# The last stage's programs placed in the block of the second cross attention

### What does this kernel compute?

```python
x = _layernorm(x + _L1_xattn_ref(x, ctx_4096, mask, Wq, Wk, Wv, Wo, q_norm_w, k_norm_w))  # 32 heads, 8 KV heads, HD 128
x = _layernorm(x + _L1_ffn_ref(x, W, b, A, B, router_W, router_b))
return x

def _L1_ffn_ref(x, W, b, A, B, router_W, router_b):      # E = 8, R = 16, SCALING = 2
    q = x[:, 107:-1, :].mean(axis=1)
    routing = softmax(q @ router_W.T + router_b)
    base = x @ W.T + b
    t = einsum('bsd,erd->bser', x, A)
    return base + einsum('bser,eor,be->bso', t, B, routing) * SCALING
```

### Which lines change?

The function of the last stage becomes a class whose programs are appended to the five engine programs of the cross attention, in the same block. Its tiles lie in memory and banks that the cross attention has finished with, and it waits on that stage's semaphores for them. The router's sums over tokens are made batch by batch, on VectorE behind each batch's `xT` low part, and the residual additions of the bias on GpSimd behind each batch's root. On TensorE `base(4)` and the second low-rank product stand in front of the router logits.

```diff
 # cross1_stage, GpSimd, last units (u = t - 4)
                     if UNITS - B <= u:
                         batch_rstd(pool, m, n4, u % B)
+                        if u % B >= 2:
+                            last.residual(pool, u % B - 2)
 # VectorE
                     if u >= UNITS - B:
                         batch_low(dve, m, n4, u % B, kt[:, :])
+                        if u % B:
+                            last.query(dve, u % B - 1)
 # TensorE, behind the last transposes
                 turn_batch(UNITS - 1)
+                last.tensor(pe)
 # likewise at the ends of the other programs: last.sync, last.gpsimd, last.scalar, last.vector
...
-        retire()
-        with nc.Block() as block:
...
-            def _(pool):
-                for b in range(B):
-                    pool.tensor_tensor(m.xtok[:, b, :], m.xtok[:, b, :], m.late.bias, ALU.add).then_inc(s["res"], 1)
-                for b in range(B):
-                    batch_rstd(pool, m, n5, b)
+    def residual(self, pool, b):
+        if b == 0:
+            pool.wait_ge(self.x["ld_c"], 80)
+        pool.wait_ge(self.n4["turned"], b + 1)
+        pool.tensor_tensor(m.xtok[:, b, :], m.xtok[:, b, :], m.late.bias, ALU.add).then_inc(s["res"], 1)
+
+    def gpsimd(self, pool):
+        self.residual(pool, B - 2)
+        self.residual(pool, B - 1)
+        for b in range(B):
+            batch_rstd(pool, m, n5, b)
...
-                low_rank(0)
-                pe.wait_ge(s["q"], 1)
-                for c in range(KC):
-                    last = pe.matmul(small[0:B, 0:E_], q[:, c, :], m.late.r_w[:, c, :], start=c == 0, stop=c == KC - 1)
-                last.then_inc(s["logits"], 1)
-                low_rank(1)
-                pe.wait_ge(s["wide"], 1)
-                pe.matmul(turned, wide[:, :, :].rearrange("b e r -> b (e r)"), m.ident[0:B, 0:B], start=True, stop=True).then_inc(s["wide_T"], 1)
-                base(EARLY)
+        pe.wait_ge(self.x["pr_lo"], self.units)
+        low_rank(0)
+        pe.wait_ge(self.x["out_lo"], self.units)
+        base(self.EARLY)
+        pe.wait_ge(self.n4["lo"], B)
+        low_rank(1)
+        pe.wait_ge(s["q"], 1)
+        pe.wait_ge(self.x["add"], self.units)
+        pe.wait_ge(self.x["ld_kv"], self.ld_kv)
+        for c in range(KC):
+            last = pe.matmul(self.small[0:B, 0:E_], self.q[:, c, :], m.late.r_w[:, c, :], start=c == 0, stop=c == KC - 1)
+        last.then_inc(s["logits"], 1)
+        pe.wait_ge(s["wide"], 1)
+        pe.matmul(self.turned, self.wide.rearrange("b e r -> b (e r)"), m.ident[0:B, 0:B], start=True, stop=True).then_inc(s["wide_T"], 1)
                 for b in range(EARLY):
                     adapted(b)
...
-                for src, dst in ((m.xT_hi, q_hi), (m.xT_lo, q_lo)):
-                    ch.step(dve.tensor_reduce(dst[:, :, :].rearrange("p c b -> p (c b)"),
-                                              raw(src[:, :, :]).rearrange("p c (b s) -> p (c b) s", s=S)[:, :, Q_FIRST:Q_END], AX, ALU.add))
+    def query(self, dve, b):
+        if b == 0:
+            dve.wait_ge(self.x["split_q"], self.split_q)
+        dve.wait_ge(self.n4["lo"], b + 1)
+        for src, dst in ((m.xT_hi, self.q_hi), (m.xT_lo, self.q_lo)):
+            dve.tensor_reduce(dst[:, :, b], raw(src[:, :, b * P + Q_FIRST:b * P + Q_END]), AX, ALU.add).then_inc(s["q_part"], 1)
+
+    def vector(self, dve):
+        self.query(dve, B - 1)
+        dve.wait_ge(s["q_part"], 2 * B)
 # then the steps of before: q, logits, softmax, wide, route, t, t_lo, and for each batch add, shift, statistics
```

More of the change, by code:

```diff
@@ L1301, in cross1_stage @@
         n3 = norm_sems(sem, "n3c")
+        last = Last(m, io, sem, s, n4, (kt, turn, mixed, rows), UNITS, PIECES_Q * G, 32 * G)
         retire()
@@ L1329, in _ @@
                         sp.dma_start(m.late.bias, io["f_b"].partition_broadcast(P)).then_inc(s["ld_c"], 16)
-                        sp.wait_ge(s["ld_c"], 80)
                         break
@@ L1340, in _ @@
                     sp.dma_start(raw_o[:, :, :], wo[g, :, :, :]).then_inc(s["ld_o"], 16)
+                last.sync(sp)
             @block.gpsimd
@@ L1413, in _ @@
                         roots(t)
+                last.gpsimd(pool)
             @block.tensor
@@ L1600, in _ @@
                         for h in range(Q):
-                            last = act.activation(prob[:, u % 2, h, :], prob[:, u % 2, h, :], ACT.Exp, bias=peak[:, u % 2, h:h + 1],
+                            last_exp = act.activation(prob[:, u % 2, h, :], prob[:, u % 2, h, :], ACT.Exp, bias=peak[:, u % 2, h:h + 1],
                                                   accum_out=total[:, u % 2, h:h + 1])
-                        last.then_inc(s["exp"], 1)
+                        last_exp.then_inc(s["exp"], 1)
+                last.scalar(act)
             @block.vector
@@ L1689, in _ @@
                                           raw(out_hi[:, u % 2, :, :]).rearrange("p h n -> p (h n)"), ALU.subtract).then_inc(s["out_lo"], 1)
+                last.vector(dve)
 INNER = 1792
@@ L2478 @@
 Q_FIRST, Q_END = 107, S - 1
[L2481 to L2506, removed]
-        retire()
-        with nc.Block() as block:
-            @block.sync
-            def _(sp):
-                for b in range(B):
[L2513 to L2517, removed]
-            def _(pool):
-                for b in range(B):
-                    pool.tensor_tensor(m.xtok[:, b, :], m.xtok[:, b, :], m.late.bias, ALU.add).then_inc(s["res"], 1)
-                for b in range(B):
-                    batch_rstd(pool, m, n5, b)
[L2524 to L2528, removed]
-                    for c in range(KC):
[L2530 to L2541, removed]
-                low_rank(0)
-                pe.wait_ge(s["q"], 1)
-                for c in range(KC):
-                    last = pe.matmul(small[0:B, 0:E_], q[:, c, :], m.late.r_w[:, c, :], start=c == 0, stop=c == KC - 1)
-                last.then_inc(s["logits"], 1)
-                low_rank(1)
-                pe.wait_ge(s["wide"], 1)
-                pe.matmul(turned, wide[:, :, :].rearrange("b e r -> b (e r)"), m.ident[0:B, 0:B], start=True, stop=True).then_inc(s["wide_T"], 1)
-                base(EARLY)
[L2552 to L2574, removed]
-                for src, dst in ((m.xT_hi, q_hi), (m.xT_lo, q_lo)):
-                    ch.step(dve.tensor_reduce(dst[:, :, :].rearrange("p c b -> p (c b)"),
-                                              raw(src[:, :, :]).rearrange("p c (b s) -> p (c b) s", s=S)[:, :, Q_FIRST:Q_END], AX, ALU.add))
[L2579 to L2587, removed]
-                dve.wait_ge(s["wide_T"], 1)
-                ch.step(dve.tensor_copy(route[:, :], turned))
-                for n in range(2):
-                    bs = slice(4 * n, 4 * n + 4)
-                    dve.wait_ge(s["low"], n + 1)
-                    dve.tensor_tensor(t[:, bs, :], low[n][:, :].rearrange("p (b s) -> p b s", b=4), bc(route[:, bs], 2, [P, 4, S]),
-                                      ALU.mult).then_inc(s["t"], 1)
-                for n in range(2):
-                    bs = slice(4 * n, 4 * n + 4)
-                    dve.wait_ge(s["t_hi"], n + 1)
-                    dve.tensor_tensor(t_lo[:, bs, :], t[:, bs, :], raw(t_hi[:, bs, :]), ALU.subtract).then_inc(s["t_lo"], 1)
-                def shifted(b):
-                    dve.wait_ge(n5["rstd"], b + 1)
-                    dve.tensor_scalar(shift[:, b:b + 1], m.meanvar[:, b, 0:1], m.rstd[:, b:b + 1], -1.0, ALU.mult, ALU.mult).then_inc(s["shift"], 1)
-                for b in range(B):
-                    dve.wait_ge(s["rows"], b + 1)
-                    dve.wait_ge(s["res"], b + 1)
-                    dve.tensor_tensor(m.xtok[:, b, :], m.xtok[:, b, :], rows[b % len(rows)][:, :], ALU.add).then_inc(s["add"], 1)
-                    if b:
-                        shifted(b - 1)
-                    dve.wait_ge(s["add"], b + 1)
-                    batch_stats(dve, m, n5, b)
-                shifted(B - 1)
@@ L2615, with __init__, small, sync @@
-STAGES = (hydra_stage, cross0_stage, ffn0_stage, self_stage, cross1_stage, lora_stage)
+class Last:
+    def __init__(self, m, io, sem, x, n4, banks, units, split_q, ld_kv):
+        self.m, self.io, self.x, self.n4, self.units, self.split_q, self.ld_kv = m, io, x, n4, units, split_q, ld_kv
+        kt, turn, mixed, rows = banks
+        self.EARLY = 4
+        self.w_hi, self.w_lo = m.late.q_hi[:, 0, :, :], m.late.q_lo[:, 0, :, :]
+        self.a_hi, self.a_lo = m.late.kv_hi[:, 0, :, 0:P], m.late.kv_lo[:, 0, :, 0:P]
+        self.b_hi, self.b_lo = m.late.o_hi[:, 0, 0, :], m.late.o_lo[:, 0, 0, :]
+        spare = first_q(m).rearrange("p c n -> p (c n)")
+        self.t = spare[:, 0:B * S].rearrange("p (b s) -> p b s", b=B)
+        self.t_hi, self.t_lo = (x[:, 1, :, :].rearrange("p c (a s) -> p (c a) s", s=S) for x in (m.late.kv_hi, m.late.kv_lo))
+        taken = itertools.count(B * S, P)
+        def small(rows, n):
+            o = next(taken)
```

(114 more changed lines are left out.)

### What does the profiler show before the change?

The page is one execution under the profiler, slowest core; times in us unless marked ns, Lnnn a source line. Parts: engine busy times, 40 slices in busy tenths (PEclk is TensorE's granted clock), DMA queues, the critical chain, the costliest instruction groups (busy, mean ns, idle before and its releaser), DMA issues. The chain is left out here.

```text
span 1613.3 us, 29442 instructions
## 1 busy us (share of the span) xinstructions
PE 1546.1 (96%) x10964; PEld 1292.5 (80%) x10964; DVE 945.1 (59%) x1708; ACT 796.6 (49%) x2404; POOL 752.7 (47%) x615
## 2 busy tenths in 40 slices
PE   8999999999998999989999889999999999999997
PEld 5887988888876678777777678888888888888875
DVE  3968303333376888677766745555555555555656
ACT  3353325444443555437988645444455444554432
POOL 1303225444342898744433556555454555554413
PEclk9999999999999999999999999999999999999998
DMA  5010200010321354004001021010110110100001
GB/s 190 1 40 2 59 21 22 21 42 2 106 80 41 104 183 154 30 2 124 2 2 54 27 95 48 30 53 19 48 40 27 40 37 30 34 27 14 1 1 52
DMA packets 62258, 76.81 MB, mean 48 GB/s; under 512 B 12265, under 2 KB 41445, under 8 KB 62118
## 3 DMA queue, kind: packets, MB, share of 16 engines
q1 hardware_dynamic: 61798, 74.64, 14.6%
q0 software_dynamic: 320, 0.29, 0.2%
HBM read 72.82 MB, written 2.10 MB: 46 GB/s over the span
## 5 line engine op out<-in xcount | busy, mean ns | idle before, releaser
L1380 POOL TENSOR_TENSOR xa_rs<-xa_ms,minus_half 128x5 f32<-128x5 f32 x64 | 74.6, 1166 | 149.9 <-DVE xa_ms L1660 149.8
L1387 POOL TENSOR_TENSOR xa_prob<-xa_prob,xa_inv 128x512 f32<-128x512 f32 x64 | 66.6, 1040 | 139.8 <-DVE xa_inv L1627 139.8
L957 POOL TENSOR_TENSOR xa_prob<-xa_prob,xa_inv 128x1024 f32<-128x1024 f32 x32 | 61.3, 1917 | 139.8 <-DVE xa_inv L1249 139.8
L1655 DVE TENSOR_REDUCE xa_ssq<-pre 128x4 f32<-128x512 f32 x64 | 43.9, 686 | 131.9 <-ACT pre L1587 131.9
L1601 ACT ACTIVATE xa_prob<-xa_prob,xa_peak 128x128 f32<-128x128 f32 x256 | 99.8, 391 | 41.9 <-DVE xa_peak L1671 41.9
L109 PE MATMUL late_bank<-late_q_hi,xT_hi 128*128 128x512 f32 x284 | 117.7, 414 | 0.0
L1228 DVE TENSOR_REDUCE xa_peak<-xa_score 128x4 f32<-128x1024 f32 x32 | 39.1, 1223 | 132.8 <-PE xa_score L1046 132.8
L2005 DVE SCALAR_TENSOR_TENSOR ff_acc<-ff_ring,ff_sT,ff_acc 128x512 f32<-128x512 f32 x140 | 100.2, 747 | 24.9 <-ACT ff_acc L1958 16.0
L111 PE MATMUL late_bank<-late_q_lo,xT_hi 128*128 128x512 f32 x284 | 112.4, 396 | 0.0
L110 PE MATMUL late_bank<-late_q_hi,xT_lo 128*128 128x512 f32 x284 | 112.3, 395 | 0.0
L1587 ACT ACTIVATE pre<-late_bank 128x512 f32<-128x512 f32 x64 | 38.2, 597 | 140.4 <-PE late_bank L111 140.4
(11 more groups left out here) (461 smaller groups left out, 4992.3 us busy)
## 6 DMA issues: line engine op xcount, KB each, us to landing
pre<-in_wq SPq DMA_DIRECT2D x8, 1024.0 KB, 5.5
late_raw_o<-in_wo SPq DMA_DIRECT2D x8, 1024.0 KB, 5.3
pre<-in_wq SPq DMA_DIRECT2D x16, 192.0 KB, 3.4
pre<-in_wo SPq DMA_DIRECT2D x16, 192.0 KB, 3.9
ff_dn_q<-in_down_w SPq DMA_DIRECT2D x5, 512.0 KB, 3.8
ff_dn_z<-in_down_z SPq DMA_DIRECT2D x5, 512.0 KB, 5.5
ff_dn_s<-in_down_s SPq DMA_DIRECT2D x5, 512.0 KB, 6.6
pre<-in_xT SPq DMA_DIRECT2D x8, 256.0 KB, 5.9
```

Of the source, the lines that this page charges most:

```text
L957: pool.tensor_tensor(prob[:, t % 3, :, :], prob[:, t % 3, :, :], bc(inv[:, t % 3, :], 2, [P, Q, KEYS]), ALU.mult).then_inc(s["norm"], 1)
L1380: pool.tensor_tensor(rs[:, :], ms[:, :], m.minus_half[:, 0:Q + 1], ALU.pow).then_inc(s["rs"], 1)
L1387: pool.tensor_tensor(prob[:, u % 2, :, :], prob[:, u % 2, :, :], bc(inv[:, u % 2, :], 2, [P, Q, S]), ALU.mult).then_inc(s["norm"], 1)
L1655: dve.tensor_reduce(ssq[:, 0:Q], qn[:, :, :], AX, ALU.add).then_inc(s["ssq"], 1)
```

### How fast was the old version?

| what | value |
|---|---|
| time, median of 3 runs | 1612.35 us |
| profiled execution: time, span | 1615.1 us, 1613.3 us |
| TensorE matmul busy | 1546.1 us (96%) |
| VectorE busy | 945.1 us (59%) |
| ScalarE, GpSimd busy | 796.6 us (49%), 752.7 us (47%) |
| mean granted TensorE clock | 0.986 of full |

### What happened to the run time?

The edit hardly moved the run time (+0.33%).

The changed kernel takes 1619.01 us (median of 12 runs, 1616.64 to 1620.05); the kernel before 1613.95 us (median of 12, 1610.94 to 1615.38). The ratio is 1.0033, 95% interval 1.0025 to 1.0041: slower by 5.3 us, between 4.0 and 6.6. The profiled execution took 1616.64 us with a span of 1614.8 us; it is the fastest of the twelve, while the profiled one of the kernel before (1615.1 us) lies above its median.

What follows compares the result with a forecast made beforehand. The prediction took the last 35 us as what the change acts on, with TensorE's gaps and clock deciding. First add of rows 1.2 us earlier, row products about 2.6 us slower: +1.4 us, 1613.7 us; range 1610.0 to 1617.5.

Steps and rivals of the forecast that it cites:

- the way to the logits: TensorE before the router logits: 36 matmuls instead of twelve, 8.6 us at 0.24; logits end 1.7 us later than before.
- its way to a slower kernel: Residual addition ahead of the last scaling delays transposes 1.1 us, both slow stretches paid: 1617.5 us; chance of slower 0.25.
- the second slow stretch: Row products behind the logits: TensorE idles some 4 us first, then the slow clock costs about 2.6 us.
- the gain behind the logits: From logits to first add of rows: residual additions gone, small VectorE steps shrink; 5.0 us estimated instead of 7.87.
- the price of the sums: VectorE before the last batch's add and normalization: router sums of batch 5 add about 0.4 us.
- the boundary: Between last transposes and low-rank products: the wait where the two blocks meet is removed, about 1.7 us.

### Why was the prediction wrong?

The main cause of the loss is TensorE's new order: one base product and the second low-rank product stand in front of the router logits. That order put into the kernel before, and nothing else, made it 0.37% slower (0.25 to 0.50%), as much as the whole change (0.33%, 0.25 to 0.41%). The changed kernel with the old order put back is 0.14% faster than the kernel before (0.05 to 0.23%). So the order costs some 7.6 us inside the merged block (5.3 + 2.3), and all the rest of the change gains some 2.3.

How it costs: 24 matmuls at 0.23 us, 5.6 us, which used to run beside the softmax and the routing, now delay the logits. Only a part of that comes back: with the old order put back the first row product (one of the three matmuls for each batch that add the adapters' rows) starts 6.5 us behind the logits' start, in the changed kernel 4.65 us. Behind the logits TensorE waits 1.5 us for the softmax and 2.4 us for the scaled low-rank rows, its granted clock falls to 0.50 (1.2 GHz), and the first twelve row products take 0.43 us each. From the first row product to VectorE's last add it was 14.2 us before, 16.65 us after, and 14.2 us again where matmuls whose results are not used (6 and 8 of them, or 12 and 17) filled the two waits. So in these traces the order costs 5.6 - 1.85 + 2.5, some 6.2 us.

The prediction was 1613.7 us, +1.4 us, in a range of 1610.0 to 1617.5; measured were 1619.01 us and +5.3 us. Its terms, in us from the start of VectorE's last add in the attention (the predicted ones count from an add 0.4 us later than in the trace before, as the prediction put that much of the router's sums in front of it):

| point | before | predicted | after |
|---|---|---|---|
| low-rank products start | 5.5 | 3.7 | 4.8 |
| router logits end | 11.2 | 12.5 | 15.0 |
| first add of rows | 19.1 | 17.5 | 21.0 |
| last add of rows | 32.4 | 33.4 | 35.9 |

- The step that failed is the way to the logits. The prediction let the low-rank products start earlier by the block boundary's 1.7 us and had the logits end 1.7 us later than before, "if the clock holds through the shorter gap". The boundary's wait of 1.68 us did go, but the wait in front of the last transposes grew from 1.65 to 2.86 us: a residual addition on GpSimd began just ahead of the last scaling, which took 1.48 us in place of 0.55. In the profiled execution the clock then fell all the same, so that the twelve low-rank products took 4.1 us and not 2.8. Together that is the 2.5 us between 12.5 and 15.0. The prediction had both as its way to a slower kernel, and put nothing for them in its sum.
- That way came to 1617.5 us, 5.2 above the 1612.35 us from which the prediction counted; measured were 5.3 above 1613.95, the median of twelve runs of the kernel before. That the two come so close is in part luck, as the traces account for 3.8 us only.
- The collision was not a matter of chance in these traces. In the changed kernel and in the three variants of it whose additions stand straight behind GpSimd's root, GpSimd began 0.06 to 0.07 us ahead of the last scaling, and the scaling took 1.48 us. That VectorE is later because it has to see a semaphore first, while GpSimd goes on with its own next instruction, is argued and not shown. The Trainium skill (SBUF — State Buffer, "SBUF: two separate sides") says that GpSimd and a VectorE instruction that needs the port pair they share lock each other out: the one that starts first holds the pair for its whole length and the other fully blocks. The trace agrees: in the changed kernel's last batch but one the addition took 1.29 us from 1569.05, and the scaling, begun 0.07 us behind it, ended 0.29 us behind its end. With the additions made to wait for the scaling it takes 0.55 us again and the kernel is 0.18% over the one before.
- Right was the second slow stretch: 2.6 us expected, 2.5 us measured by filling the wait.
- Right in its cause, but too large, was the gain behind the logits. Without GpSimd's additions beside them the two small VectorE steps went from 1.42 and 1.27 us to 0.22 and 0.21 us (so too where only the order was changed, since the additions had ended before these steps), and from logits to the first row product it takes 4.3 us in place of 7.0. To the first add of rows it is 6.0 us, where 5.0 were predicted and 7.9 were measured before, since the first rows come at the slow clock already.
- Right was the price of the sums: the two reductions of 0.23 us in front of the last attention add cost about 0.3 us, 0.4 expected.
- Missed was what the order is worth as a whole. The sum booked the longer way to the logits against the shorter chain behind them, but both gains, the boundary and the quieter chain, were to be had without moving the products: with the old order put back the two VectorE steps took 0.22 and 0.21 us as well.

The two traces account for some 3.8 us (3.5 us between the last attention add and the last row add, 0.3 us in front of it). Of the 5.3 us (4.0 to 6.6), the rest is not shown by them; which stretches run at the low clock differs from execution to execution, and one trace holds one of them.

### What carries over to other kernels?

Work that is ready early is not always best done first: here products that need nothing from a short chain on other engines did better behind the start of that chain, where they covered it and the granted clock stayed at 1.00. When two stages are merged, change the order of the engines' work in a separate step, for the one can hide what the other gains. An addition placed on GpSimd right behind the instruction that releases VectorE began first in all four traces that have it so, and the VectorE step took 1.48 us in place of 0.55; made to wait for the VectorE step that counts, it cost that step nothing.

### What did the hardware show that was not expected?

TensorE's clock behind the same wait is not the same in each execution. Four kernels are alike up to the low-rank products. Their wait of 2.86 to 2.87 us in front of the last transposes was followed by 1.2 GHz in two traces (the changed kernel, and that kernel with 12 and 17 unused matmuls in the waits behind the logits) and by 2.4 GHz in two (the changed kernel with the old order put back, and with 6 and 8 unused matmuls). The price is about 1.5 us for transposes and low-rank products. A shorter wait did not keep the clock either: with the additions made to wait for the scaling, 1.94 us of waiting were followed by a stretch of 3.1 us at 1.2 GHz. Of the twelve low-rank products all ran slowly in the kernel before, six in the changed kernel and none in the two traces with 2.4 GHz. The Trainium skill (TensorE: Matmul & The Clock Gate, "What's actually happening") calls the number of slow matmuls at a kernel's start run-variable; these traces show such variation late in a kernel as well. The 3.9 us of waits behind the logits, with the turning of the routing in between, were followed by 1.2 GHz in all three traces that have them unfilled.

VectorE's additions with both inputs in SBUF can also be held up beside GpSimd: the 128 x 32 sum of the router's two halves took 0.19 us in the changed kernel, and 1.22 us where the residual additions ran beside it. In the kernel before, with the additions beside it too, it took 0.29 us, and the 128 x 32 scaling behind it 1.19 us, against 0.18 us in the changed kernel.
